# Graph network kernel: the product of scan and one-hot in the ranking on GpSimd, and gate-table zero stores split between ranking and sorting

### What is the reference?

```python
x = x + L0_gnn(h, src, dst, ...)              # two GCN convolutions
x = x + L1_gnn(h, src, dst, ...)              # attention over the edges into a node
x = x + L2_gnn(h, edge_index, ...)            # mean over both edge directions, twice
x = x + L3_gnn(h, edge_attr_32, ..., edge_index)
# in L3, the gates of the edges do not depend on x:
e_t = leaky_relu(edge_attr @ W1e + b1e, 0.1) @ W2e + b2e
msgs = x_t[src] * e_t * dp_scale
aggregated = segment_sum(msgs, dst)
```

### What was edited?

In the ranking, the product of scan and one-hot is issued by GpSimd in place of VectorE. One-hot and scan get two buffers each, of which two lie in tiles that are free in this stage. A new semaphore, `owned`, counts GpSimd's products: TensorE's sums wait for it, and so does VectorE's next use of the same buffer. GpSimd waits for the scan and, before it writes over a product, for the sums that read it. SyncE stores one slice of zeros a turn in place of two; the sorting stores two for each pair of gate groups in place of one, and five full slices and a short one behind its loop in place of one and a short one.

```diff
--- before.py
+++ after.py
@@ -544,13 +544,14 @@
             return c.enter_context(nc.sbuf_tensor(name, shape, dt))
         block_r = sb("r_block", [P, 2, CE])
         same_r = sb("r_same", [P, 2, CE])
-        hot, run = (whole[:].bitcast(BF16)[:, 0:CE] for whole in (y_all, h_all))
+        hots = [whole[:].bitcast(BF16)[:, 0:CE] for whole in (y_all, h_all)]
+        runs = [t_all[:].bitcast(BF16)[:, 0:CE], sb("r_run", [P, CE])[:]]
         own = h3[:].rearrange("p t d -> p (t d)")[:, 0:2 * CE].rearrange("p (b n) -> p b n", b=2)
         carry = sb("r_carry", [P, 1], F32)
         ps_r = c.enter_context(nc.psum_tensor("r_ps", [P, 2, CH, 2], F32))
         rows_in = [sem(f"r_rows{b}") for b in range(2)]
-        chain, ranked, taken = sem("r_chain"), sem("r_ranked"), sem("r_taken")
-        K = 4
+        chain, owned, ranked, taken = sem("r_chain"), sem("r_owned"), sem("r_ranked"), sem("r_taken")
+        K = 3
         gates = gate_tiles(c, "r")
         with nc.Block() as block:
             @block.sync
@@ -569,8 +570,7 @@
                             for m in range(2):
                                 n = i * 4 + (2 * b + m + 2)
                                 gate_load(sp, gates, n, m, n, False)
-                        for z in range(2):
-                            zero(sp, zero_gate, (i * 4 + (2 * b + z)) * ZW)
+                        zero(sp, zero_gate, (i * 2 + b) * ZW)
                         if not last:
                             sp.wait_ge(chain, i * (2 * K) + (b * K + 2))
                             rows(i + 1, b)
@@ -588,23 +588,37 @@
                     for b in range(2):
                         t = Steps(dve, chain, turn=i, per=2 * K, base=b * K)
                         dve.wait_ge(rows_in[b], i * 64 + 64)
+                        hot, run = hots[b], runs[b]
+                        if not first:
+                            dve.wait_ge(owned, i * 2 + (b - 1))
                         t.link(nc.vector.tensor_scalar(hot, block_r[:, b, :], lane[:, 0:1], None, ALU.is_equal))
                         gate_bend(dve, gates, i * 4 + 2 * b, 0)
                         t.link(nc.vector.tensor_tensor_scan(run, same_r[:, b, :], hot,
                                                             0.0 if first and b == 0 else carry[:, 0:1], ALU.mult, ALU.add))
                         t.did(nc.vector.tensor_copy(carry[:], run[:, CE - 1:CE]))
                         gate_bend(dve, gates, i * 4 + (2 * b + 1), 1)
-                        if not first:
-                            dve.wait_ge(ranked, i * 2 + (b - 1))
-                        t.link(nc.vector.tensor_tensor(own[:, b, :], run, hot, ALU.mult))
                 turn(0, True)
                 with dve.Fori(1, NCH // 2) as i:
                     turn(i, False)
 
+            @block.gpsimd
+            def _(pool):
+                def turn(i, first):
+                    for b in range(2):
+                        pool.wait_ge(chain, i * (2 * K) + (b * K + 2))
+                        pool.nop(nofuse=True)
+                        if not first:
+                            pool.wait_ge(ranked, i * 2 + (b - 1))
+                            pool.nop(nofuse=True)
+                        nc.gpsimd.tensor_tensor(own[:, b, :], runs[b], hots[b], ALU.mult).then_inc(owned, 1)
+                turn(0, True)
+                with pool.Fori(1, NCH // 2) as i:
+                    turn(i, False)
+
             @block.tensor
             def _(pe):
                 def rank(i, b, first):
-                    pe.wait_ge(chain, i * (2 * K) + (b * K + K))
+                    pe.wait_ge(owned, i * 2 + (b + 1))
                     if not first:
                         pe.wait_ge(taken, i * 2 + (b - 1))
                     for k in range(CH):
@@ -651,7 +665,6 @@
                 take(NCH // 2 - 1, 1, True)
                 for b in range(2):
                     act.wait_ge(gates.stored[b], 16 * SG_RANK // 2)
-            idle(block, "gpsimd")
 
     end_phase()
 
@@ -674,15 +687,16 @@
                 def turn(i, first):
                     for b in range(2):
                         gate_load(sp, gates, i * 2 + b, b, i * 2 + (SG_RANK + b), first)
-                gate_done = 2 * NCH
+                gate_done = NCH
                 turn(0, True)
                 with sp.Fori(1, PAIRS) as i:
                     turn(i, False)
-                    zero(sp, zero_gate, (i + (gate_done - 1)) * ZW)
-                rest = range((gate_done + PAIRS - 1) * ZW, ZG, ZW)
+                    for z in range(2):
+                        zero(sp, zero_gate, (i * 2 + (gate_done - 2 + z)) * ZW)
+                rest = range((gate_done + 2 * (PAIRS - 1)) * ZW, ZG, ZW)
                 for at in rest:
                     zero(sp, zero_gate, at, min(ZW, ZG - at))
-                sp.wait_ge(zr, 16 * (gate_done + PAIRS - 1 + len(rest)))
+                sp.wait_ge(zr, 16 * (gate_done + 2 * (PAIRS - 1) + len(rest)))
 
             @block.vector
             def _(dve):
```

### What did one profiled run look like?

How to read it: one execution, slowest core, us unless ns; L and a number is a source line. 1 busy time by engine, 2 the same in 40 slices (tenths; PEclk the granted TensorE clock), 3 DMA queues, 4 the chain that set the end, 5 groups by cost and what they waited for, 6 DMA issues and landing times. The chain is left out here.

```text
span 6668.1 us, 149829 instructions
## 1 busy us (share of the span) xinstructions
PE 4859.2 (73%) x58935; PEld 3380.5 (51%) x58935; DVE 3907.1 (59%) x4081; ACT 2088.3 (31%) x5585; POOL 3167.6 (48%) x2864
## 2 busy tenths in 40 slices
PE   1556777775879668888477877749896997577765
PEld 1444666665434334444277767634443543366664
DVE  6778988888110366666687667940002002588887
ACT  0222236775000068888565445620000000000000
POOL 0000008885647167750166555727563663166664
PEclk8667988887889689999777777869996988587787
DMA  5996446775979466655143333419994986255553
GB/s 172 316 312 220 165 146 262 279 285 226 328 258 365 138 218 226 229 215 184 71 185 149 137 136 137 176 61 364 329 338 166 363 321 223 84 190 190 189 185 127
DMA packets 538289, 1444.34 MB, mean 217 GB/s; under 512 B 83014, under 2 KB 400648, under 8 KB 477576
## 3 DMA queue, kind: packets, MB, share of 16 engines
q1 hardware_dynamic: 445322, 1283.50, 53.8%
q0 software_dynamic: 65856, 102.87, 4.6%
q10 hardware_dynamic: 26656, 51.39, 2.1%
HBM read 1084.81 MB, written 352.74 MB: 216 GB/s over the span
## 5 line engine op out<-in xcount | busy, mean ns | idle before, releaser
L210 POOL DMA_INDIRECT gate_b<-mv_rows,mv_idx x1568 | 1768.4, 1128 | 520.0 <-issue 478.1
L1405 PE MATMUL ps_h<-ring,h 128*128 128x512 bf16 (+1 forms) x4116 | 863.3, 363 | 182.5 <-DMA ring<-adjT_s 147.4
L3019 POOL TENSOR_TENSOR g_msg<-g_msg 128x455 f32<-128x455 f32 x343 | 599.1, 1752 | 394.0 <-DVE g_msg L2867 394.0
L1405 PEld LDWEIGHTS ps_h<-ring,h 128*128 128x128 bf16 x4116 | 387.8, 100 | 625.3 <-issue 264.3
L2989 ACT ACTIVATE g_msg<-g_psg,g_expw 128x64 f32<-128x64 f32 x2401 | 533.1, 349 | 469.5 <-PE g_psg L2942 437.3
L3286 POOL TENSOR_TENSOR q_msg<-q_msg 128x448 f32<-128x448 f32 x343 | 478.8, 1401 | 322.2 <-DVE q_msg L3195 322.2
L1455 DVE COPY high<-ps_h 128x512 f32<-128x512 f32 x42 | 29.1, 692 | 996.7 <-PE ps_l L1410 996.7
L1444 ACT COPY low<-ps_l 128x448 f32<-128x448 f32 x42 | 22.4, 532 | 1597.8 <-PE ps_l L1410 1597.8
L1410 PE MATMUL ps_l<-ring,h 128*64 128x448 bf16 x4116 | 445.7, 356 | 0.0
L840 POOL IOTA f_spare_i<- 128x8 int32 x1 | 0.1, 134 | 915.7 <-POOLq L106 915.7
L2867 DVE TENSOR_TENSOR g_msg<-g_msg 128x455 f32<-128x455 f32 x343 | 356.9, 1051 | 106.4 <-ACT g_msg L2992 105.7
(11 more groups left out here) (389 smaller groups left out, 10603.4 us busy)
## 6 DMA issues: line engine op xcount, KB each, us to landing
ring<-adjT_s SPq DMA_DIRECT2D x196, 1568.0 KB
ring<-adj_s SPq DMA_DIRECT2D x98, 1568.0 KB
adj_s<-m_strip SPq DMA_DIRECT2D x49, 1568.0 KB
adjT_s<-m_strip SPq DMA_DIRECT2D x49, 1568.0 KB
g_rows<-sloc_d SPq DMA_DIRECT2D x49, 1568.0 KB, 7.5
g_rowd<-dloc_d SPq DMA_DIRECT2D x49, 1568.0 KB, 6.7
q_rows<-sloc_d SPq DMA_DIRECT2D x49, 1568.0 KB, 6.6
q_gates<-gate_b SPq DMA_DIRECT2D x343, 224.0 KB, 2.7
```

What stands on the lines that cost most here:

```text
L210: nc.gpsimd.indirect_dma_start(gate_b, bass.IndirectOffsetOnAxis(ap=mv_idx[:, b, k:k + 1], axis=0), mv_rows[:, b, k * D:(k + 1) * D], None ...
L1405: nc.tensor.matmul(sums(ps_h[:, bank, h], h), h3[:, k, 0:P], moving(t, h), start=k == 0, stop=k == NT - 1)
L3019: nc.gpsimd.tensor_tensor(msg[:, b, 2, :], msg[:, b, 1, :], upper(b, 1), ALU.subtract).then_inc(last, 1)
```

### How fast was the old version?

| | us |
|---|---|
| time, median of 3 runs (lowest, highest) | 6662.7 (6661.4, 6663.5) |
| the profiled execution's own time | 6669.7 |
| its span | 6668.1 |

### Did it help?

The kernel needs nearly the same time, 0.39% more.

| | kernel before | changed kernel |
|---|---|---|
| time, median of 6 runs (lowest, highest), us | 6663.1 (6661.4, 6667.9) | 6684.4 (6679.5, 6707.3) |
| ratio, with its 95% interval | | 1.0039 (1.0023 to 1.0054) |
| profiled execution, own time, us | 6669.7 | 6707.3 |
| its span, us | 6668.1 | 6705.5 |

The change makes the kernel slower, by 21 us of the medians. The profiled execution of the changed kernel is the slowest of its six, so its span isn't to be set against the medians; its turns can be read all the same: from the third on they repeat within 0.1 us.

What follows compares the result with a forecast made beforehand. VectorE's order was taken to set the ranking's pace; scan 8.74 + 0.15 + product 8.2 + compare 1.29 + bend 1.23 + gaps 0.1 = 19.7 us against 18.45, 30 us over 25 turns, giving 6692 us, range 6655 to 6715.

Steps and rivals of the forecast that it cites:

- Step 1: Ranking turns: taking the product (2.28 us a turn) off VectorE only lengthens its 3.69 us idle time and saves nothing.
- Step 2: Zero stores: halving them in the ranking relieves DMA, which ends no wait there; in the sorting DMA has room.
- Step 3: Ranking turns: VectorE's next compare, due 1.4 us behind the scan, waits for GpSimd's product, estimated at 8.2 us.
- Step 4: Ranking turn summed to 19.7 us against 18.45: 1.2 us more, over 25 turns 30 us.
- Two terms: In the turn's sum: GpSimd's product of 4096 columns at 8.2 us, and the compare behind it at 1.29 us.
- The rest of the terms: In the turn's sum: scan 8.74 us, 0.15 to the product's start, first bend 1.23, gaps 0.1.
- That 8.6 us: Ranking turns: TensorE's chain, 8.6 us after the scan, would be hidden behind the compare's 9.6.
- first rival: Ranking turns: compare not held up, TensorE better fed, higher clock; turn about 17.5 us, kernel 6640 us; faster given 0.1.
- The danger that the carry, too, is held: Ranking turns: product also holds up the carry, up to 8 us more a turn, kernel near 6860 us; no separate chance.

### Why was the prediction right, and which terms were off?

**Main cause.** The kernel got 21 us slower (6663.1 to 6684.4 us) because VectorE's next compare, in its fast form, makes next to no progress while GpSimd's product runs, and the compare is the first thing that VectorE does towards its next scan. The compare, 1.29 us before, has a record of 7.9 to 8.0 us in the changed kernel and ends 1.07 to 1.09 us behind the product in every turn. A turn grew from 18.48 to 19.25 us, 19.2 us over 25 turns. With the compare written so that it has one SBUF input and no fast mode, it took 4.41 us, ran beside a product just as long, and the turn was 18.48 us again. With the product 0.97 us longer, the turn was 0.97 us longer.

**It is no semaphore.** The compare waits for the product of the turn before the last, which was long done, and its record starts at once behind the second bend. The slow form of the compare has the very same waits and doesn't stand still. The fast form is held and not merely slowed: behind a product 0.97 us longer it still ended 1.1 us after it. The runs show that the form of the compare decides, and not what the two instructions share. The Trainium skill, "SBUF — State Buffer", section "Who interferes with whom", says that VectorE and GpSimd share a pair of ports as an exclusive lock, which a `tensor_scalar` in its two-port mode takes, while an instruction with at most one SBUF input outside these modes keeps clear of GpSimd. Both halves agree with the traces here, though no trace names an instruction's mode: 7.94 us for the `tensor_scalar` beside a product, 4.41 us for the form with one SBUF input, which was the same with every product and also in the first turn, where there was none.

**Step 1, the gain is nothing.** The prediction said that taking the product off VectorE (2.28 us in each of 26 turns) would save nothing, since VectorE idled 3.4 to 3.7 us in each turn before the first bend, for TensorE's and ScalarE's part of the gates. Right, and now shown rather than argued: with the product issued twice on VectorE the kernel before kept its time (ratio 0.9998, interval 0.9985 to 1.0010), at 18.47 us a turn with 1.4 us of idle time left.

**Step 2, the zero stores are nothing.** It said that DMA ended no wait in these turns and that the sorting had room. Right: with the stores back in the ranking and the product still on GpSimd, a turn was 19.25 us as in the changed kernel, with DMA busy 0.97 against 0.84 of the time from 105 to 610 us. The other way round, with the stores moved and the compare not held, a turn was 18.48 us as in the kernel before, with DMA at 0.85 against 0.97. So a share of 0.97 looks like a limit and isn't one there. The sorting took 1.6 us more in the changed kernel, of which the stores, moved back, returned 0.3; in a kernel with no store moved and the product issued twice on VectorE it took 1.2 us more as well. The rest of the difference has no shown cause, and it was gone by the second stage behind the sorting.

**Step 3, the product holds up the compare.** Right, and it was readable from the kernel before: a VectorE TENSOR_SCALAR that had started beside a GpSimd product of a later stage ended 1.65 us after that product, though its shortest instance of 49 took only 1.85 us from its own start. The same place shows the hold the other way round. GpSimd's product there took 2.45 us, against a median of 0.93, and it had started while a VectorE TENSOR_TENSOR with two SBUF inputs was running (its row in the timeline, then the product and the TENSOR_SCALAR in the line view):

```profile
5997.82 1.88 DVE L3188 TENSOR_TENSOR q_hot<-q_iota,ids 128x3328 bf16<-128x3328 bf16 x1
...
L3286 POOL TENSOR_TENSOR q_msg<-q_msg x343: 926/933/2489, 5786.8 to 6615.7; 128x448 f32<-128x448 f32 x172
...
L3179 DVE TENSOR_SCALAR q_rows<-q_rows,lane_p x49: 1852/2517/2520, 5779.8 to 6596.8; 128x6272 bf16<-128x6272 bf16 x49
```

That VectorE holds GpSimd in this way is a reading of these rows; no run tests it.

**Step 4, the sum.** It gave 19.7 us a turn and 30 us in all, against 19.25 and 19.2 measured: the mechanism was right, and its size came out half as much again too high. Two terms were off. The product was put at 8.2 us by scaling a GpSimd product of 3136 f32 columns (6.27 us); it took 7.93. The compare was added in full, 1.29 us, behind the product; it needed 1.07 us more, as if its start-up had passed while it waited. The row of the later stage had the same 0.2 us in it: 1.65 us behind the product, against 1.85 alone. The rest of the terms made 10.23 us in the timeline (0.21 to the product's start, 1.28 from the compare's end to the scan's start, 8.74 for the scan), close to the 10.22 that the sum had. A turn has only 0.8 us between the two chains that compete for it, so 0.5 us of error in the sum is worth more than half of the effect. What limits the loss is TensorE's chain, which would have released the bend 8.6 us behind the scan in any case: only what the compare's end exceeds it by is paid for. That 8.6 us was right: 8.62 from the scan's end to ScalarE's end in the changed kernel.

**The ways to the other side.** The prediction's first rival was that, without the hold-up, turns would fall to 17.5 us and the kernel to 6640, by a better fed TensorE and a higher granted clock; it gave no sum for the 17.5. That would not have come: with the compare free of GpSimd, TensorE's granted clock in the ranking was 0.66 of full speed, as in the kernel before, and the turn 18.48 us. The danger that the carry, too, is held (6860 us) didn't come either: the carry (the one-column copy of the scan's end) starts at 300.76 us and the product 0.18 us later.

**What stays open.** The medians differ by 21 us and the turns account for 19.2; the rest is within the interval. With the wider product the median was 37 us above the kernel before, where its turns give 43.5, also within its interval. The profiled executions differ by 37 us in span, of which 18.4 stand ahead of the second stage behind the sorting. From there on the code is the same in all kernels. From that stage's first to its last compare into the same tile the six profiles took 598 us (before), 591 (changed), 602 (stores back), 591 (compare not held), 593 (product twice) and 600 (product wider), and from there to the end 5064, 5090, 5079, 5067, 5065 and 5057 us. The kernel with the longest ranking has the shortest rest, so these differences don't follow the change. Why they come was not looked into.

### What carries over to other kernels?

Before work is moved to GpSimd, look at what VectorE does while it would run: the fast one-input compare here made next to no progress beside a GpSimd product, so that both simply added up, and if such an instruction stands ahead of the critical instruction the product's whole length enters the path, up to the slack of the chain beside it. If overlap is needed, a slower form of the VectorE instruction that doesn't meet GpSimd can be the faster choice: 4.41 us beside the product against 7.94. Here that only undid the loss (18.48 us a turn, as before), since the product had never been on the path. And an engine's work costs only what goes beyond the idle time in its turn: doubling an instruction is a cheap test, as 60 us of added work here cost nothing.

### What did the runs show of the hardware?

- An instruction that is held up shows no wait: the compare's record starts at its normal place and lasts 7.94 us, counts as busy (VectorE 500.6 of 525 us) and has no releaser. The minimum of the line view, 1286 ns, gives it away.
- A held compare needs only 1.07 to 1.09 us behind the product, against 1.29 us alone (in turns of either buffer, and 1.07 to 1.10 with the wider product).
- GpSimd's bf16 product costs 7.93 us for 4096 columns and 8.89 us for 4608, 1.89 ns a column in between and 1.94 on the whole; an f32 product of 3136 columns took 6.27 us, 2.0 ns a column, so the narrower type gains next to nothing. The Trainium skill, "GPSIMD Engine Reference", section "Elementwise — side-by-side cycle accounting", gives about 2.6 cycles an element for `tensor_tensor` at 1.2 GHz, by which 4096 columns would be an estimated 8.9 us; the measured 7.93 us is less and decides.
- The scan, 8.74 us, is the same in every kernel here, whichever buffers it uses (8.68 us for the first, which takes no carry).
